# Keys' low part, value projection, weight casts and fillers placed anew around the fourth norm of an eight-core transformer kernel

## The chip, the cores and the metric

One Trainium2 chip, all eight NeuronCores. Each core computes one element of the batch and shares nothing with the others while it runs. A core has five engines with queues of their own: TensorE (PE, with its weight loads as PEld), VectorE (DVE), ScalarE (ACT), GpSimd (POOL) and SyncE (SP), which here only issues transfers. The metric is the device time of the slowest core in microseconds, so one late core is enough to set it.

## The reference, cut to what matters

Each core gets x (256 x 256) and a context of 77 x 256. Four residual blocks follow, each on a layer norm of x:

```python
x = x + L0_xattn(layernorm(x), ctx)   # cross attention, self attention, gelu FFN (256-1024-256), three own norms
x = x + L0_ffn(layernorm(x))          # fp8: quantize_e4m3(x) @ quantize_e4m3(weight).T in fp16, + bias
x = x + L1_xattn(layernorm(x), ctx)   # 16 heads of 16, keys and values from the context, boolean mask
x = x + L1_ffn(layernorm(x))          # 8 experts (256 x 256 each), two chosen per row by a router
```

The change touches the seam of the first three: the sum of x with the first block's last norm, the layer norm behind it and its quantisation to fp8 (fourth norm), and the keys and values of L1_xattn. These depend on the context alone and are computed early, in waiting time.

## The kernel before

Everything lies in SBUF. The 256 rows or 256 features are cut into two streams s = 0 and 1 of 128 each. Each stream has a ring of three PSUM banks, and two more banks (`obank`) take the attention outputs and the sum of the feed-forward block. Every engine walks through one list, `SCHEDULE` (line 140), and issues its own part of each phase; so the order in that list is the order in each engine's queue, and semaphores join them. A bank of the ring is given to each phase that fills one, in the order of the list (`JOBS`), and `free` makes TensorE wait until the phase three jobs back has been read.

Norms 0 to 6 stand in the list. A norm is `stats` and `aggr` (VectorE: mean and variance), `rstd` (GpSimd: (variance + eps) to the power -0.5, line 494) and `norm` (VectorE: Z). Norm 3 closes the feed-forward block: its Z is multiplied by rstd and added to X in `x_add` (line 841). Norm 4 is the fourth residual's input norm, transposed by TensorE (`z_fp8`, line 1141), cast to fp8 by VectorE (979) and to fp16 by ScalarE (691), multiplied with the fp8 weights (`ffn8`, line 1102 with `w8`), and added to X (986).

Around it stand phases of L1_xattn that need no x: `k` 2 (key projection; ScalarE rounds it to `q_hi`, line 603, and VectorE computes the rest as `q_lo`, line 858), `ks` 2 0 (TensorE spreads the heads by selection matrices: lines 1191 for the high part and 1196 for the low part, 78 columns each, then ScalarE copies to `Ks`), and `vproj` 2 (value projection, 1102, copied to `Vx`). ScalarE rounds the first four blocks of the expert weights at `rstd` 4 and the other four at `rstd` 5 (line 712). VectorE builds the fp16 copy of the fp8 weights in two parts, `w8_setup` 0 inside the second attention (lines 949 to 954) and `w8_setup` 1 ahead of norm 3 (956 to 962).

`KEEP_UP` (line 222) says how many filler matmuls (line 1092, on a constant tile `busy`, 256 columns, results never read) TensorE issues ahead of a phase, for stream 0 and stream 1. They stand in the queue ahead of the phase's wait.

The lines of the profile are those of the kernel before. In the changed kernel lines 1092, 1102, 1141, 1191, 1196 are 1094, 1104, 1143, 1198, 1203.

Of the kernel before, what the change touches and what calls it, by code (L numbers as in the profile page):

```python
# [40 lines left out]
STREAMS = (0, 1)  # L41
# [96 lines left out]
def layernorm(n):  # L138
    return [("stats", n), ("aggr", n), ("rstd", n), ("norm", n)]
# [5 lines left out]
    + layernorm(1) + [("z_t", 1)]  # L145
    + attention_phases(1)
    + layernorm(2) + [("z_t", 2), ("ffn1", 0), ("mask_setup",), ("ffn1", 1), ("w8_setup", 1), ("ffn2",)]
    + layernorm(3) + [("k", 2), ("ks", 2, 0), ("vproj", 2), ("x_add",)]
    + layernorm(4) + [("z_fp8",), ("ffn8",)]
    + layernorm(5) + [("z_t", 5)]  # L150
    + attention_phases(2)
    + layernorm(6) + [("z_t", 6), ("x_copy",), ("router",), ("route",), ("expert", 0), ("expert", 1), ("w_t",), ("expert", 2),
# [60 lines left out]
for _ph in SCHEDULE:  # L213
# [3 lines left out]
    for _s in STREAMS:  # L217
        for _e in jobs_of(_ph, _s):
# [6 lines left out]
    ('ot', 0, 1): (2, 0),  # L225
    ('ao_t', 0): (4, 0), ('z_t', 1): (13, 0), ('qk', 1): (8, 0), 
# [3 lines left out]
    ('ot', 2, 1): (3, 0), ('ao_t', 2): (5, 0), ('z_t', 6): (13, 0), ('router',): (1, 0),  # L230
}
# [1 line left out]
SIGNALS = ("stored", "bank_full", "dve_read", "act_read", "dve_step", "act_step", "pool_step", "hi_ready",  # L233
           "var_ready", "z_ready", "resid_ready", "x_biased", "negmax_ready", "pv_done", "o_full", "o_read_0", "o_read_1",
           "fp16_ready", "feat_rounded", "feat_split", "gelu_split", "logits_ready", "expl_ready", "weights_ready",
           "wt_full", "wt_copied", "bias_full")


class Counter:
# [34 lines left out]
def build(nc, x, ctx_in, mask0, mask1, mask1_t, weights, w8_t, cols, rows, router_t, router_b, b_experts,  # L274
          constants, out):
    ex = ExitStack()
    with ex:
# [267 lines left out]
        def _(eng):  # L545
# [6 lines left out]
            for ph in SCHEDULE:  # L552
# [124 lines left out]
                elif name == "ffn1":  # L677
                    for s in STREAMS:
                        if c.news("bank_full", s, JOB_OF[ph] + 1):
                            eng.wait_ge(sems["bank_full"][s], JOB_OF[ph] + 1)  # L680
                        b = bank[s][(JOB_OF[ph]) % RING]
                        for m in range(2):
                            f = FB // 2 * s + 2 * ph[1] + m
                            ins = a_.activation(gelu[s][:, 2 * ph[1] + m, :], b[:, m * S:(m + 1) * S], ACT.Gelu, bias=col[:, B_FI + f:B_FI + f + 1])
                            ins.then_inc(c.counted("act_read" if m == 1 else "act_step", s), 1)
                elif name == "z_fp8":
                    for s in STREAMS:
                        if c.unread(s, ph):
                            eng.wait_ge(*c.reader(s, ph))
                        a_.activation(absorb[s][:, 0:1], col[:, 0:1], ACT.Copy).then_inc(c.counted("act_step", s), 1)  # L690
                        a_.activation(fp16f[s][:, :, :], fp8f[s][:, :, :], ACT.Copy).then_inc(c.counted("fp16_ready", s), 1)
                elif name == "ffn8":
                    for s in STREAMS:
                        if c.news("bank_full", s, JOB_OF[ph] + 1):
                            eng.wait_ge(sems["bank_full"][s], JOB_OF[ph] + 1)
                        b = bank[s][(JOB_OF[ph]) % RING]
                        a_.activation(out16[s][:, :], b[:, 0:D], ACT.Copy).then_inc(c.counted("act_read", s), 1)
                elif ph == ("oproj", 0):

                    for i in range(SPLITS):  # L700
                        eng.wait_ge(w_in[W_COLS["fi" if i < SPLITS_FI else "fo"][2]], 16)
                        a_.activation(w_hi[:, split_cols(i)], w[:, split_cols(i, SPLIT_FIRST)], ACT.Copy).then_inc(ffn_hi_ready, 1)
                elif ph in (("rstd", 4), ("rstd", 5)):

                    for s in STREAMS:
                        if c.news("o_full", s, 1):
                            eng.wait_ge(sems["o_full"][s], 1)
                    first = ph[1] == 4
                    eng.wait_ge(w_in[W_COLS["ex0" if first else "ex2"][2]], 16 if first else 32)
                    for i in range(SPLITS_EX):  # L710
                        i += 0 if first else SPLITS_EX
                        a_.activation(w_hi[:, split_cols(i)], w[:, split_cols(i, SPLIT_FIRST)], ACT.Copy).then_inc(ex_hi_ready, 1)
                elif name == "x_copy":

                    for s in STREAMS:
                        if c.unread(s, ("z_t", 6)):
                            eng.wait_ge(*c.reader(s, ("z_t", 6)))
                        a_.activation(feat_hi[:, :, tile(s)], feat[:, :, tile(s)], ACT.Copy).then_inc(x_rounded, 1)

                    s = 1  # L720
                    if c.news("z_ready", s, Z_COUNT[6]):
                        eng.wait_ge(sems["z_ready"][s], Z_COUNT[6])
                    b = bank[s][JOB_OF["oproj", 2] % RING]
                    a_.activation(X[:, s, :], b[:, 0:D], ACT.Copy).then_inc(c.counted("act_read", s), 1)
                elif name == "route":
                    for s in STREAMS:
                        if c.news("logits_ready", s, 1):
                            eng.wait_ge(sems["logits_ready"][s], 1)
                        a_.activation(scr[s][:, 1, :], scr[s][:, 0, :], ACT.Exp).then_inc(c.counted("expl_ready", s), 1)
                elif name == "w_t":  # L730
                    for s in STREAMS:
                        eng.wait_ge(sems["wt_full"][s], 1)
                        a_.activation(wt[s][:, :], obank[s][0:NE, 0:P], ACT.Copy).then_inc(c.counted("wt_copied", s), 1)

        @block.vector
        def _(eng):
# [19 lines left out]
            for ph in SCHEDULE:  # L756
# [78 lines left out]
                elif name == "x_add":  # L835
                    eng.wait_ge(rstd_ready, rstd_count(3, 0))
                    for s in STREAMS:
                        eng.wait_ge(*c.own(s))
                        if c.news("x_biased", s, 1):
                            eng.wait_ge(sems["x_biased"][s], 1)  # L840
                        v.scalar_tensor_tensor(X[:, s, :], Z[:, s, :], rstd[:, s:s + 1], X[:, s, :], ALU.mult, ALU.add).then_inc(c.counted("dve_step", s), 1)
                elif name == "ctx":
                    eng.wait_ge(mask0_in, 16)
                    v.tensor_scalar(mask_rows[:, :], mask_rows[:, :], 1.0 / QSCALE, NEG, ALU.mult, ALU.max).then_inc(mask_ready, 1)
                elif name in ("q", "k", "qk"):
                    if ph == ("k", 0):

                        eng.wait_ge(mask_ready, 2)
# [95 lines left out]
                elif ph == ("w8_setup", 0):  # L944
# [7 lines left out]
                    setup(v.tensor_scalar(mag, raw8, FP8_MAX, -FP8_MAX, ALU.min, ALU.max))  # L952
                    setup(v.tensor_scalar(large, mag, 0.5, None, ALU.mult))
                    setup(v.tensor_copy(f8, large, saturate=False))
                elif ph == ("w8_setup", 1):
                    setup(v.tensor_copy(large, f8))
                    setup(v.tensor_scalar(large, large, 2.0, None, ALU.mult))
                    setup(v.tensor_tensor(large, large, small, ALU.subtract))
                    setup(v.tensor_tensor(mag, mag, mag, ALU.mult))
# [103 lines left out]
        def _(eng):  # L1063
# [55 lines left out]
            for ph in SCHEDULE:  # L1119
# [39 lines left out]
                elif name == "vproj":  # L1159
# [3 lines left out]
                    for s in STREAMS:  # L1163
                        b = free(s, ph)
                        for t in range(at["kt"]):
# [2 lines left out]
                            left = (lambda k: ctx_t[:, k, 0:NK]) if at["ctx"] else (lambda k: feat[:, k, tile(t)])  # L1168
                            last = project(o, left, lambda k: W(at["w"] + "v", k, s * P, (s + 1) * P))
                        fill(last, s, ph)  # L1170
                elif name in ("ks", "qs"):
                    a, key = ph[1], name == "ks"
                    wide = NKP if key and ATT[a]["ctx"] else S
# [292 lines left out]
```

## Time and profile before

| what | value |
| --- | --- |
| time, median of 3 runs | 142.13 us (142.10 to 142.25) |
| profiled execution | 142.29 us |
| its span, slowest core | 140.3 us |
| spans of the eight cores | 138.2 to 140.3 us |
| TensorE busy | 128.9 us (92%), 1012 matmuls |
| VectorE busy | 84.2 us (60%) |
| ScalarE busy | 61.9 us (44%) |
| GpSimd busy | 44.2 us (31%) |

A timeline row reads: start, duration, engine, line, operation, written tile <- read tiles, shapes, count, and in brackets the idle time ahead of it with what ended it. Neighbours of one kind are merged, and the end of a merged matmul row is modelled: a tail of some 0.16 to 0.28 us follows the last one, in which the next kind already runs. The distance from one row's start to the next is therefore the time that a group takes in the queue. Fillers count as busy, so 92% says nothing of useful work. The granted clock is a share of the 2.4 GHz level.

### The profile page before, as it was taken

How to read it: one execution, taken by the hardware profiler on the slowest of the kernel's cores; microseconds unless marked ns; L12 is line 12 of the kernel's file. 1: busy time of each engine (PE TensorE's matmuls, PEld its weight loads, DVE VectorE, ACT ScalarE, POOL GpSimd, SP SyncE). 2: the span in 40 equal slices, each digit the busy share in tenths (PEclk: the TensorE clock that was granted, in tenths of full speed). 3: DMA queues.
4: the chain of work that ended last, by engine and by line, in shares of the span. 5: the costliest groups of instructions: out<-in, count | busy, mean ns of one | idle time of the engine just before them, and what ended most of it. 6: DMA issues, size and time to landing. Idle time of an engine off the chain costs nothing. (4 is left out here: it accounts for less than half of the span.)

```text
span 140.3 us, 2678 instructions; the slowest of 8 cores (138.2 to 140.3 us)
## 1 busy us (share of the span) xinstructions
PE 128.9 (92%) x1012; PEld 106.2 (76%) x1012; DVE 84.2 (60%) x280; ACT 61.9 (44%) x141; POOL 44.2 (31%) x64
## 2 busy tenths in 40 slices
PE   6879989999979789999999997999999999999990
PEld 6759966587868666668799997998786668787760
DVE  2637384546225997824759999254287225779653
ACT  4343538587267258855427411693502661130100
POOL 8400740008999000000830002606000998340000
PEclk9999999999999999999999998699999999999999
DMA  4799998700000693000000000000000000000002
GB/s 111 163 369 253 345 342 272 266 12 0 0 0 0 177 327 100 5 0 0 0 5 0 0 0 2 5 0 0 0 0 5 2 0 0 0 5 0 0 0 75
DMA packets 3888, 9.96 MB, mean 71 GB/s; under 512 B 1231, under 2 KB 2212, under 8 KB 3236
## 3 DMA queue, kind: packets, MB, share of 16 engines
q1 hardware_dynamic: 3732, 9.78, 22.2%
q8 instruction: 8, 0.13, 0.3%
q10 hardware_dynamic: 144, 0.02, 0.2%
q14 instruction: 4, 0.03, 0.1%
HBM read 9.53 MB, written 0.26 MB: 70 GB/s over the span
## 5 line engine op out<-in xcount | busy, mean ns | idle before, releaser
L1092 PE MATMUL ring<-busy 128*128 128x256 f32 x178 | 29.8, 310 | 1.1 <-POOL busy L470 1.1
L1092 PEld LDWEIGHTS ring<-busy 128*128 128x128 f32 x178 | 25.1, 206 | 2.6 <-issue 1.2
L646 ACT ACTIVATE probs<-ring 77x512 f32<-77x512 f32 (+1 forms) x32 | 16.9, 594 | 6.5 <-PE ring L1262 6.4
L492 POOL TENSOR_TENSOR rstd<-ve,half_neg 128x1 f32<-128x1 f32 x6 | 3.3, 555 | 35.8 <-DVE ve L778 35.8
L507 POOL TENSOR_TENSOR w_lo<-w,w_hi 128x512 fp32r<-128x512 f32 x8 | 9.9, 1277 | 11.0 <-DVE mpad L902 11.0
L884 DVE TENSOR_REDUCE mxv<-ring 128x2 f32<-128x512 f32 x16 | 10.0, 685 | 3.4 <-PE ring L1227 3.4
L1196 PE MATMUL ring<-q_lo,sel 128*128 128x256 f32 (+1 forms) x48 | 9.7, 300 | 1.3 <-DVE q_lo L858 1.3
L603 ACT ACTIVATE q_hi<-ring,col 128x256 fp32r<-128x256 f32 (+1 forms) x12 | 4.9, 424 | 12.7 <-PE ring L1102 12.4
L858 DVE SCALAR_TENSOR_TENSOR q_lo<-ring,col,q_hi 128x256 fp32r<-128x256 f32 (+1 forms) x12 | 4.8, 418 | 8.8 <-ACT q_hi L603 8.7
L536 POOL TENSOR_TENSOR w_lo<-w,w_hi 128x512 fp32r<-128x512 f32 x8 | 9.9, 1282 | 0.0
L1191 PE MATMUL ring<-q_hi,sel 128*128 128x256 f32 (+1 forms) x48 | 9.4, 292 | 0.2 <-ACT q_hi L603 0.2
L494 POOL TENSOR_TENSOR rstd<-ve,half_neg 128x2 f32<-128x2 f32 x4 | 2.9, 714 | 21.2 <-DVE ve L786 21.2
L881 DVE TENSOR_REDUCE mxv<-ring 128x4 f32<-128x308 f32 x16 | 6.8, 472 | 4.1 <-PE ring L1224 4.0
L1196 PEld LDWEIGHTS ring<-q_lo,sel 128*128 128x128 f32 x48 | 7.4, 200 | 2.2 <-DVE q_lo L858 2.2
L1113 PE MATMUL obank<-probs,Vx 77*17 77x256 f32 (+1 forms) x128 | 8.5, 382 | 0.2 <-ACT probs L646 0.2
L1060 DVE SCALAR_TENSOR_TENSOR X<-ring,scr,X 128x256 f32<-128x256 f32 x16 | 6.7, 477 | 2.8 <-PE ring L1392 2.8
L1254 PE MATMUL ring<-Qs,Ks 64*77 64x256 f32 (+1 forms) x64 | 7.4, 307 | 0.5 <-DVE mxv L884 0.5
L1102 PE MATMUL ring<-feat,w 128*128 128x256 f32 x32 | 7.6, 386 | 0.1
L1191 PEld LDWEIGHTS ring<-q_hi,sel 128*128 128x128 f32 x48 | 7.1, 189 | 0.8 <-ACT q_hi L603 0.4
L1254 PEld LDWEIGHTS ring<-Qs,Ks 64*77 64x77 f32 (+1 forms) x64 | 4.3, 163 | 4.0 <-issue 3.5
L1262 PE MATMUL ring<-max_t,sel_max 64*77 64x256 f32 (+1 forms) x64 | 6.7, 281 | 0.3 <-DVE max_t L908 0.3
L1102 PEld LDWEIGHTS ring<-feat,w 128*128 128x128 f32 x32 | 5.8, 190 | 1.3 <-DMA w<-in_weights 0.3
(189 smaller groups left out, 282.4 us busy)
## 6 DMA issues: line engine op xcount, KB each, us to landing
w<-in_weights SPq DMA_DIRECT2D x4, 1024.0 KB, 11.3
w<-in_weights SPq DMA_DIRECT2D x6, 256.0 KB, 8.8
w<-in_weights SPq DMA_DIRECT2D x2, 768.0 KB, 13.8
row<-in_rows SPq DMA_DIRECT2D x1, 1408.0 KB, 10.6
X<-in_x SPq DMA_DIRECT2D x1, 256.0 KB, 3.0
w_raw<-in_w_t SPq DMA_DIRECT2D x1, 256.0 KB
out<-X SPq DMA_DIRECT2D x2, 128.0 KB, 1.8
ctx_raw<-in_ctx SPq DMA_DIRECT2D x1, 77.0 KB
```

The lines of the kernel that those rows point to most:

```text
L507: g.tensor_tensor(w_lo[:, split_cols(i)], w[:, split_cols(i, SPLIT_FIRST)], w_hi[:, split_cols(i)].bitcast(F32), ALU.subtract).then_inc(ex ...
L536: g.tensor_tensor(w_lo[:, split_cols(i)], w[:, split_cols(i, SPLIT_FIRST)], w_hi[:, split_cols(i)].bitcast(F32), ALU.subtract).then_inc(ff ...
L646: a_.activation(probs[s][0:np_, 2 * (gb % 2) + row_half(s, ph[3]), :], b[0:np_, :], ACT.Exp, scale=QSCALE).then_inc(c.counted("act_read", ...
L881: ins = v.tensor_reduce(mxv[s][:, :, j, p, :], scores[:, :, :, 0:NK], AX.X, ALU.max)
L884: ins = v.tensor_reduce(mxv[s][:, :, hp // 2, p, hp % 2], b[:, :].rearrange("p (t k) -> p t k", t=TT), AX.X, ALU.max)
L1060: v.scalar_tensor_tensor(X[:, s, :], b[:, h * D:(h + 1) * D], scr[s][:, 7, j:j + 1], X[:, s, :], ALU.mult, ALU.add).then_inc(c.counted("dv ...
L1092: mm(b[:, 0:2 * P], busy[:, 0:P], busy[:, :], start=True, stop=True)
L1102: last = mm(o, left(k), right(k), start=first and k == 0, stop=end and k == n - 1)
L1113: last = mm(obank[j][32 * g:32 * g + HD + 1, s * S:(s + 1) * S], Vx[a][s][0:np_, t, 4 * j + g, :], src, start=t == 0 and s == 0, stop=t == ...
L1191: mm(b[:, j * wide:(j + 1) * wide], sel[:, 2 * key, hp, :], q_hi[s][:, int(key), 0:wide], start=first and j == 0, stop=True, skip_group_ch ...
L1196: last = mm(b[:, j * wide:(j + 1) * wide], sel[:, 2 * key + 1, hp, :], q_lo[s][:, int(key), 0:wide], start=False, stop=True, skip_group_ch ...
L1254: mm(b[0:np_, h * S:(h + 1) * S], Ks[a][s][rows, 2 * j + h, t * P:t * P + np_], Qs[s][rows, 2 * j + h, :], start=a != 2 and h == 0, stop=T ...
```

## The change

Six edits. (1) In the list, `vproj` 2 moves ahead of `x_add`, and `ks` 2 0 behind `rstd` 4. (2) VectorE's low part of the keys (line 858) becomes a phase of its own, `k_lo`, behind `rstd` 4; ScalarE's high part stays. (3) ScalarE's casts of expert weights become phases `ex_hi` 0, behind `x_add` in the list, and `ex_hi` 1, behind `ffn8`. (4) The fillers: `k` 2 from 2 to 1, `ks` 2 0 from 4 to 0, `z_fp8` from 10 to 3, and five for each stream in a new place, behind the signal that the stream's sum with x is there (`x_summed`, a new semaphore). (5) The cast of line 956 moves from `w8_setup` 1 to `w8_setup` 0. (6) ScalarE's copy of one column ahead of each fp16 cast (line 690) goes.

```diff
--- before.py
+++ after.py
@@ -145,8 +145,8 @@
     + layernorm(1) + [("z_t", 1)]
     + attention_phases(1)
     + layernorm(2) + [("z_t", 2), ("ffn1", 0), ("mask_setup",), ("ffn1", 1), ("w8_setup", 1), ("ffn2",)]
-    + layernorm(3) + [("k", 2), ("ks", 2, 0), ("vproj", 2), ("x_add",)]
-    + layernorm(4) + [("z_fp8",), ("ffn8",)]
+    + layernorm(3) + [("k", 2), ("vproj", 2), ("x_add",), ("ex_hi", 0)]
+    + [("stats", 4), ("aggr", 4), ("rstd", 4), ("k_lo",), ("ks", 2, 0), ("norm", 4), ("z_fp8",), ("ffn8",), ("ex_hi", 1)]
     + layernorm(5) + [("z_t", 5)]
     + attention_phases(2)
     + layernorm(6) + [("z_t", 6), ("x_copy",), ("router",), ("route",), ("expert", 0), ("expert", 1), ("w_t",), ("expert", 2),
@@ -225,7 +225,7 @@
     ('ot', 0, 1): (2, 0),
     ('ao_t', 0): (4, 0), ('z_t', 1): (13, 0), ('qk', 1): (8, 0), 
     ('ot', 1, 1): (4, 0), ('ao_t', 1): (5, 0), ('z_t', 2): (13, 0), ('ffn1', 0): (7, 0),
-    ('k', 2): (2, 0), ('ks', 2, 0): (4, 0), ('z_fp8',): (10, 0), ('ffn8',): (11, 0), ('z_t', 5): (28, 0), ('q', 2): (5, 0),
+    ('k', 2): (1, 0), ('x_add',): (5, 5), ('vproj', 2): (2, 0), ('z_fp8',): (3, 0), ('ffn8',): (11, 0), ('z_t', 5): (28, 0), ('q', 2): (5, 0),
     ('mt', 2, 0): (2, 0), ('mt', 2, 1): (3, 0), ('ot', 2, 0): (1, 0),
     ('ot', 2, 1): (3, 0), ('ao_t', 2): (5, 0), ('z_t', 6): (13, 0), ('router',): (1, 0),
 }
@@ -233,7 +233,7 @@
 SIGNALS = ("stored", "bank_full", "dve_read", "act_read", "dve_step", "act_step", "pool_step", "hi_ready",
            "var_ready", "z_ready", "resid_ready", "x_biased", "negmax_ready", "pv_done", "o_full", "o_read_0", "o_read_1",
            "fp16_ready", "feat_rounded", "feat_split", "gelu_split", "logits_ready", "expl_ready", "weights_ready",
-           "wt_full", "wt_copied", "bias_full")
+           "wt_full", "wt_copied", "bias_full", "x_summed")
 
 
 class Counter:
@@ -687,7 +687,6 @@
                     for s in STREAMS:
                         if c.unread(s, ph):
                             eng.wait_ge(*c.reader(s, ph))
-                        a_.activation(absorb[s][:, 0:1], col[:, 0:1], ACT.Copy).then_inc(c.counted("act_step", s), 1)
                         a_.activation(fp16f[s][:, :, :], fp8f[s][:, :, :], ACT.Copy).then_inc(c.counted("fp16_ready", s), 1)
                 elif name == "ffn8":
                     for s in STREAMS:
@@ -700,12 +699,12 @@
                     for i in range(SPLITS):
                         eng.wait_ge(w_in[W_COLS["fi" if i < SPLITS_FI else "fo"][2]], 16)
                         a_.activation(w_hi[:, split_cols(i)], w[:, split_cols(i, SPLIT_FIRST)], ACT.Copy).then_inc(ffn_hi_ready, 1)
-                elif ph in (("rstd", 4), ("rstd", 5)):
+                elif name == "ex_hi":
 
                     for s in STREAMS:
                         if c.news("o_full", s, 1):
                             eng.wait_ge(sems["o_full"][s], 1)
-                    first = ph[1] == 4
+                    first = ph[1] == 0
                     eng.wait_ge(w_in[W_COLS["ex0" if first else "ex2"][2]], 16 if first else 32)
                     for i in range(SPLITS_EX):
                         i += 0 if first else SPLITS_EX
@@ -838,11 +837,14 @@
                         eng.wait_ge(*c.own(s))
                         if c.news("x_biased", s, 1):
                             eng.wait_ge(sems["x_biased"][s], 1)
-                        v.scalar_tensor_tensor(X[:, s, :], Z[:, s, :], rstd[:, s:s + 1], X[:, s, :], ALU.mult, ALU.add).then_inc(c.counted("dve_step", s), 1)
+                        v.scalar_tensor_tensor(X[:, s, :], Z[:, s, :], rstd[:, s:s + 1], X[:, s, :], ALU.mult, ALU.add).then_inc(c.counted("x_summed", s), 1)
                 elif name == "ctx":
                     eng.wait_ge(mask0_in, 16)
                     v.tensor_scalar(mask_rows[:, :], mask_rows[:, :], 1.0 / QSCALE, NEG, ALU.mult, ALU.max).then_inc(mask_ready, 1)
-                elif name in ("q", "k", "qk"):
+                elif name in ("q", "k", "qk") and ph != ("k", 2) or name == "k_lo":
+
+                    if name == "k_lo":
+                        ph = ("k", 2)
                     if ph == ("k", 0):
 
                         eng.wait_ge(mask_ready, 2)
@@ -952,8 +954,8 @@
                     setup(v.tensor_scalar(mag, raw8, FP8_MAX, -FP8_MAX, ALU.min, ALU.max))
                     setup(v.tensor_scalar(large, mag, 0.5, None, ALU.mult))
                     setup(v.tensor_copy(f8, large, saturate=False))
+                    setup(v.tensor_copy(large, f8))
                 elif ph == ("w8_setup", 1):
-                    setup(v.tensor_copy(large, f8))
                     setup(v.tensor_scalar(large, large, 2.0, None, ALU.mult))
                     setup(v.tensor_tensor(large, large, small, ALU.subtract))
                     setup(v.tensor_tensor(mag, mag, mag, ALU.mult))
@@ -1168,6 +1170,11 @@
                             left = (lambda k: ctx_t[:, k, 0:NK]) if at["ctx"] else (lambda k: feat[:, k, tile(t)])
                             last = project(o, left, lambda k: W(at["w"] + "v", k, s * P, (s + 1) * P))
                         fill(last, s, ph)
+                elif name == "x_add":
+
+                    for s in STREAMS:
+                        eng.wait_ge(sems["x_summed"][s], 1)
+                        keep_up(s, ph, free(s, ("ks", 2, 0)))
                 elif name in ("ks", "qs"):
                     a, key = ph[1], name == "ks"
                     wide = NKP if key and ATT[a]["ctx"] else S
```

TensorE's queue from the end of the feed-forward block to the fp8 product, before (q_hi, q_lo: parts of the keys; w,ctx_t: value projection; Z: norm 4):

```order
L1092 MATMUL ring<-busy 128x256 x2
L1102 MATMUL ring<-ctx_t,w 128x78 x4
L1092 MATMUL ring<-busy 128x256 x4
L1191 MATMUL ring<-q_hi,sel 128x78 x4
L1196 MATMUL ring<-q_lo,sel 128x78 x4
L1191 MATMUL ring<-q_hi,sel 128x78 x4
L1196 MATMUL ring<-q_lo,sel 128x78 x4
L1102 MATMUL ring<-w,ctx_t 77x128 x4
L1092 MATMUL ring<-busy 128x256 x10
L1141 MATMUL ring<-const,Z 128x128 x4
L1092 MATMUL ring<-busy 128x256 x11
L1102 MATMUL ring<-w,fp16f 128x256 x4
```

The same place in the changed kernel:

```order
L1094 MATMUL ring<-busy 128x256
L1104 MATMUL ring<-ctx_t,w 128x78 x4
L1104 MATMUL ring<-w,ctx_t 77x128 x4
L1094 MATMUL ring<-busy 128x256 x10
L1198 MATMUL ring<-q_hi,sel 128x78 x4
L1203 MATMUL ring<-q_lo,sel 128x78 x4
L1198 MATMUL ring<-q_hi,sel 128x78 x4
L1203 MATMUL ring<-q_lo,sel 128x78 x4
L1094 MATMUL ring<-busy 128x256 x3
L1143 MATMUL ring<-const,Z 128x128 x4
L1094 MATMUL ring<-busy 128x256 x11
L1104 MATMUL ring<-w,fp16f 128x256 x4
```

The value projection and the ten fillers have moved ahead of the sixteen selections. The ten are the new ones of `x_add`; the first five wait for stream 0's sum and the second five for stream 1's.

ScalarE's queue at the same place, before:

```order
L624 ACTIVATE Ks_0<-ring 128x312
L624 ACTIVATE Ks_1<-ring 128x312
L613 ACTIVATE Vx_0<-ring 77x8x16
L613 ACTIVATE Vx_1<-ring 77x8x16
L712 ACTIVATE w_hi<-w 128x512 x4
L690 ACTIVATE absorb<-col 128x1
L691 ACTIVATE fp16f<-fp8f 128x256
```

and in the changed kernel:

```order
L613 ACTIVATE Vx_0<-ring 77x8x16
L613 ACTIVATE Vx_1<-ring 77x8x16
L711 ACTIVATE w_hi<-w 128x512 x4
L624 ACTIVATE Ks_0<-ring 128x312
L624 ACTIVATE Ks_1<-ring 128x312
L690 ACTIVATE fp16f<-fp8f 128x256 x2
```

The four casts of expert weights now stand ahead of the key copies and not between the value copies and the fp16 casts.

## Rows read from the trace of the kernel before

**Rows 1.** Cores: span and mean granted clock.

```profile
core 2: 140.3 us, clock 0.988
...
core 6: 138.4 us, clock 1.000
core 7: 140.0 us, clock 0.988
```

**Rows 2.** Windows of core 2: length, PE, PEld, DVE, ACT, POOL busy, clock, DMA.

```profile
85.00:86.00 1.00, 0.49 (x5) 0.49 (x5) 1.00 (x5) 0.00 (x0) 0.32 (x1) 1.00 0.00 0
...
86.40:90.00 3.60, 3.60 (x20) 3.60 (x20) 1.86 (x11) 1.64 (x6) 1.81 (x3) 0.53 0.01 2
...
46.50:51.00 4.50, 3.38 (x33) 2.74 (x34) 4.50 (x12) 1.43 (x4) 0.00 (x0) 1.00 0.91 279
```

**Rows 3.** Timeline of core 2, TensorE.

```profile
84.20 0.53 PE L1191 MATMUL ring<-q_hi,sel 128*128 128x78 f32 x4
...
90.59 0.60 PE L1141 MATMUL ring<-const,Z 128*128 128x128 f32 x4
...
96.37 0.82 PE L1141 MATMUL ring<-const,Z 128*128 128x128 f32 x4
```

**Rows 4.** Timeline of core 6, TensorE.

```profile
82.16 0.40 PE L1092 MATMUL ring<-busy 128*128 128x256 f32 x2
82.39 1.01 PE L1102 MATMUL ring<-ctx_t,w 128*128 128x78 f32 x8
83.20 0.72 PE L1092 MATMUL ring<-busy 128*128 128x256 f32 x4
83.76 0.53 PE L1191 MATMUL ring<-q_hi,sel 128*128 128x78 f32 x4
85.07 0.64 PE L1196 MATMUL ring<-q_lo,sel 128*128 128x78 f32 x4 [0.78 <-DVE q_lo L858]
...
86.43 1.08 PE L1102 MATMUL ring<-w,ctx_t 128*77 128x128 f32 x8
87.26 1.44 PE L1092 MATMUL ring<-busy 128*128 128x256 f32 x10
88.54 0.65 PE L1141 MATMUL ring<-const,Z 128*128 128x128 f32 x4
...
94.51 0.82 PE L1141 MATMUL ring<-const,Z 128*128 128x128 f32 x4
95.09 0.84 PE L1092 MATMUL ring<-busy 128*128 128x256 f32 x5
```

**Rows 5.** Timeline of core 6, VectorE, GpSimd and ScalarE.

```profile
82.86 0.76 DVE L771 BATCH_NORM_STATS2 stats<-obank 128x6 f32<-128x256 f32 x2
...
84.17 0.71 POOL L494 TENSOR_TENSOR rstd<-ve,half_neg 128x2 f32<-128x2 f32 x1 [13.31 <-DVE ve L786]
84.73 0.49 DVE L858 SCALAR_TENSOR_TENSOR q_lo<-ring,col,q_hi 128x78 fp32r<-128x78 f32 x2
85.14 0.87 DVE L841 SCALAR_TENSOR_TENSOR X<-Z,rstd,X 128x256 f32<-128x256 f32 x2
...
86.81 0.27 DVE L786 TENSOR_SCALAR ve<-mv 128x1 f32<-128x1 f32 x2
...
87.72 2.18 ACT L712 ACTIVATE w_hi<-w 128x512 fp32r<-128x512 f32 x4
87.96 0.73 DVE L802 TENSOR_SCALAR Z<-X,mv,rstd 128x256 f32<-128x256 f32 x2 [0.88 <-POOL rstd L494]
...
89.90 0.40 ACT L691 ACTIVATE fp16f<-fp8f 128x256 f16<-128x256 fp8e4 x1
```

**Rows 6.** Timeline of core 2, second attention and fp8 weights.

```profile
58.60 0.76 DVE L916 COPY o_t<-obank 128x256 f32<-128x256 f32 x2
...
60.11 0.66 PE L1285 MATMUL ring<-const,o_t 128*128 128x128 f32 x4
...
79.14 0.42 DVE L956 CAST w_large<-w_f 128x512 f32<-128x512 fp8e4 x1
```

## The prediction

> **What bounds the kernel now.** I looked at the cores first, since the time is that of the slowest. Core 2 needs 140.3 us at a mean granted clock of 0.988, core 6 138.4 us at 1.000; five of the eight cores read 0.988, cores 2 and 7 among them [rows 1]. The program and its shapes are the same, so the clock alone is a term of 1.4 us or more. The windows of core 2 show where: 1.00 up to 86 us, then 0.53 over the 3.6 us from 86.40 to 90.00, that is the lower level, 1.2 GHz, for about 3.4 us [rows 2]. No other slice of the page's clock line falls.
>
> What TensorE did before the fall: wide fillers until about 84.1 us, four narrow selection matmuls of 78 columns (line 1191), 0.78 us of idleness, twelve more narrow ones, and the fall came within the last of them or just behind [rows 3, 4]. All cores do the same here, some fall and some don't. To price the fall I line up core 2 and core 6 at the first selection: 84.20 and 83.76 us. The transposes of the fifth norm then start at 96.37 and 94.51 us [rows 3, 4], so 12.17 us against 10.75 us: the fall costs 1.42 us. To the end of the span the same difference is 56.10 against 54.64, or **1.46 us**.
>
> On core 6, where nothing falls, I read the engines side by side. VectorE works without a gap from the statistics of norm 3 to the variance of norm 4: statistics at 82.86, the low part of the keys at 84.73, sums with x at 85.14, variance ready from 86.81, and Z of norm 4 at 87.96 [rows 5]. TensorE needs that low part at 85.07, and from then on runs without a gap to 88.54, the transposes of norm 4 [rows 4]. Z's first half takes about 0.46 us to reach TensorE (94.51 is the start of the next transposes, which waited for a Z of the same kind), so it is there near 88.42. TensorE and VectorE reach this point nearly together. Whatever makes only one of them earlier gains about 0.1 us.
>
> **The change, step by step, in core 6's time.** VectorE first.
>
> One cast of the fp8 weights leaves the queue ahead of the statistics of norm 3. It lasts 0.42 us with a spacing of about 0.45 [rows 6], and VectorE works back to back there, so the statistics start at 82.41 instead of 82.86. TensorE's last product for the first stream is long done by then; the second stream's ends near 82.3 (its successor starts at 82.16 [rows 4]) and its statistics begin 0.38 us behind the first. The whole 0.45 counts. The cast now stands in the second attention, ahead of the copy of the head outputs, which started at 58.60 and lasted 0.76. It moves to 59.05 and ends at 59.81, and the transposes that read it begin at 60.11 [rows 6]. It costs nothing while these 0.3 us of cover last, and up to 0.15 us if they were absent.
>
> The low part of the keys (two operations, 0.49 us together) leaves the place between the power of norm 3 and the sums. The power started at 84.17 and takes 0.71, so at 83.72 it ends at 84.43. The sums follow about 0.04 us behind it, at **84.47 instead of 85.14**, 0.67 us earlier [rows 5]. From there the variance comes at 86.14, the power runs from 86.55 to 87.25, Z starts at 87.29 and could be transposed from 87.75. The low part stands behind the variance, 0.19 us behind its start, at 86.33 to 86.82, inside the 0.88 us that VectorE waits for the power. It costs nothing there.
>
> Now TensorE. One filler fewer moves the key projection from 82.39 to 82.27. It takes 0.81 to its successor, so the value projection stands at 83.08 and its slot ends at 83.91 (0.83, from 86.43 to 87.26 [rows 4]). Then TensorE waits for the first sum, 0.46 us behind 84.47, at 84.93. The value projection's modelled end is 83.08 + 1.08 = 84.16, so the trace would show an idle time of 0.77 us, about as long as the one it replaces. Five fillers for each stream follow. A filler is 0.12 in long runs and about 0.14 in short ones (0.84 us for five with the tail of 0.28 [rows 4]); ten take 1.36, to 86.29. The four high selections take 0.45 (1.36 us for twelve, 85.07 to 86.43), to 86.74. The first low part is ready for TensorE 0.34 us behind its start, at 86.67, just in time. Twelve more selections end at 88.09, three fillers at 88.49: **the transposes start at 88.49 instead of 88.54**, although Z was ready at 87.75. TensorE ends last here, and what VectorE gained is given back to it.
>
> ScalarE: the four casts of expert weights start at 87.72 and hold the fp16 cast back until 89.90 [rows 5]. In the new order they stand behind the value copies, start about 84.5 and end about 86.7, ahead of the first key copy, which waits for selections that end at 87.2. Two small copies of a column go too. The fp16 cast then comes right behind the fp8 one, and only the eleven fillers stand between the transposes and the next product. Core 2 shows that case, since there the transposes came later: 90.59 to 96.37 is 5.78 us, where core 6 needs 5.97 [rows 3, 4]. That is 0.19 us. The source of these casts is long loaded, as the page has no transfers in that stretch.
>
> Sum: 0.05 + 0.19 = **0.24 us** with no fall of the clock, from 0 (fillers 0.02 slower) to 0.8 + 0.19 = 1.0 us if TensorE could keep up with VectorE's 87.75. I stay near the low end, since it is worked out from TensorE's own rows.
>
> **The clock** decides the rest. The wide value projection now stands ahead of the idle time and ten wide fillers between it and the sixteen narrow selections, where before narrow, idle and narrow followed on each other for 2.7 us. A stretch with more idle time but mostly wide work lies in the second attention, 46.50 to 51.00 us: TensorE is busy 3.38 of 4.50 us there, and the granted clock is 1.00 [rows 2]. The new stretch resembles that one more than the old. I expect no core to fall. The slowest core is then core 2 without its fall, 140.3 - 1.46 = 138.84, less 0.24 gives 138.6. The profiled execution took 142.29 us for a span of 140.3, so 1.99 lie around it, and the median of the runs is 0.16 below the profiled one: 138.6 + 1.99 - 0.16 = **140.4 us**.
>
> One rule of the Trainium skill speaks against this. The page TensorE: Matmul & The Clock Gate, section PE-mode transpose, says that transposes do not count as activity for the clock as matmuls do. By that rule the selections are followed by three fillers and four transposes that don't help, where before eight wide products and ten fillers stood, and a fall behind them would give the 141.9 us of the second case below. No row here separates transposes from matmuls, so the rule adds to that case's chance and not to the sum.
>
> **The cases.**
> A, no core falls and TensorE ends last: 140.4 us, chance 0.64.
> B, TensorE keeps up with VectorE: its fillers run in waiting time, so gains come to 1.0 us instead of 0.24, 139.7 us, chance 0.08. Against it: the ten fillers can't start before the sums.
> C, at least one of eight cores still falls, around the new idle time or behind the selections. For it: the idle time is as long as before, there are as many selections, and where five of eight cores fell, a small chance left on each is a large one for the slowest. It costs as much as now, 1.46: 141.9 us, chance 0.21. Half of it lies more than 0.2% below 142.13.
> D, the slower side: the clock falls early, at the idle time behind the value projection. Then the sixteen narrow selections run at the lower level, which stretches the light work, and the lower level holds for a second spell of the same length. Price twice 1.46: 140.4 + 2.9 = 143.3 us, chance 0.07. It decides from the point where the fall comes ahead of line 1198's first selection; today it comes behind nearly all of them.
>
> **The numbers.** The prediction is A's. The range goes from B's 139.7 to just above C's, 142.0, and leaves out D and the upper tail of C. What a measurement can tell from no change is about 0.2%, 0.28 us. Faster by more: A, B and half of C, 0.82. Within: the other half of C, 0.11. Slower: D, 0.07.
>
> **What would show it.** Granted clock 1.000 on all cores and spans within 0.7 us of each other (C and D: a window near 0.5 after 85 us). Sums with x 0.67 us earlier against the last product of the feed-forward block. The low parts inside VectorE's wait for the second power. Idle time of about 0.8 us ahead of the first filler of line 1094, released by X. No idle time ahead of the transposes, which start some 0.7 us behind Z. The four casts ending before the first key copy, and the fp16 cast without a wait behind them. The prediction is wrong in its main step if a core falls, and in its small one if the transposes wait for Z.

## The result, and the profile after

The changed kernel took **140.91 us** in the median of four runs (140.48 to 141.14), the kernel before 142.19 in the same comparison. The ratio is **0.9894, with a 95% interval of 0.9868 to 0.9921**: 1.06% faster, some 1.5 us. A second comparison (the sixth experiment) gave 0.9889 [0.9858, 0.9920]. A ratio counts only executions without a die that lagged behind at a lower clock and within 1.5% of the fastest of their kernel, so a median over all executions can lie higher than the ratio says.

The cores first, as before [rows 1]. The profiled execution took 140.48 us:

```profile
core 0: 138.3 us, clock 0.998
...
core 2: 138.5 us, clock 1.000
...
core 5: 138.6 us, clock 1.000
...
core 7: 138.3 us, clock 0.994
```

The eight spans lie between 138.2 and 138.6 us. Before, five of them stood at 140.0 to 140.3, with a clock of 0.988. The 0.994 of core 7 is no fall within the work. Its windows show the low level only behind 136 us, where TensorE has no instruction left and only the output is stored:

```profile
136.00:138.00 2.00, 0.00 (x0) 0.00 (x0) 0.00 (x0) 0.00 (x0) 0.00 (x0) 0.67 0.37 131
```

(Columns as in [rows 2].) The stretch that read 0.53 on core 2 before [rows 2] reads, on the same core now:

```profile
86.40:90.00 3.60, 3.60 (x34) 3.60 (x33) 2.26 (x13) 1.66 (x4) 2.23 (x3) 1.00 0.02 7
```

TensorE is busy for the whole 3.60 us in both kernels, so its busy time hides the fall. What differs is the count behind it, 20 matmuls before and 34 now, and the granted clock, 0.53 and 1.00. The page's clock line, 40 slices of the slowest core, of the kernel before and then of the changed one, says it at a glance:

```profile
PEclk9999999999999999999999998699999999999999
```

```profile
PEclk9999999999999999999999999999999999999999
```

The order of the work around the fourth norm, in the timeline of core 5 (the last product of the feed-forward block first; I call its start F, here 82.44 us, and give all other places as distances from it, since F itself differs between cores):

```profile
82.44 0.28 PE L1368 MATMUL obank<-w_hi,q_lo 128*128 128x256 f32 x1
...
83.53 1.04 PE L1104 MATMUL ring<-w,ctx_t 128*77 128x128 f32 x8
...
84.78 2.18 ACT L711 ACTIVATE w_hi<-w 128x512 fp32r<-128x512 f32 x4
84.87 0.88 DVE L840 SCALAR_TENSOR_TENSOR X<-Z,rstd,X 128x256 f32<-128x256 f32 x2
...
85.41 1.45 PE L1094 MATMUL ring<-busy 128*128 128x256 f32 x10 [0.84 <-DVE X L840]
...
86.70 0.53 PE L1198 MATMUL ring<-q_hi,sel 128*128 128x78 f32 x4
86.75 0.51 DVE L860 SCALAR_TENSOR_TENSOR q_lo<-ring,col,q_hi 128x78 fp32r<-128x78 f32 x2
86.97 0.69 POOL L494 TENSOR_TENSOR rstd<-ve,half_neg 128x2 f32<-128x2 f32 x1 [2.13 <-DVE ve L785]
...
87.70 0.73 DVE L801 TENSOR_SCALAR Z<-X,mv,rstd 128x256 f32<-128x256 f32 x2 [0.44 <-POOL rstd L494]
...
88.46 0.60 PE L1094 MATMUL ring<-busy 128*128 128x256 f32 x3
...
88.90 0.60 PE L1143 MATMUL ring<-const,Z 128*128 128x128 f32 x4
...
89.78 0.76 ACT L690 ACTIVATE fp16f<-fp8f 128x256 f16<-128x256 fp8e4 x2 [0.68 <-DVE fp8f L981]
...
94.68 0.82 PE L1143 MATMUL ring<-const,Z 128*128 128x128 f32 x4
```

Read against [rows 4, 5]. VectorE makes the sums with x at F + 2.43, where an unfallen core of before makes them at F + 3.11. The low part of the keys (line 860) lies in VectorE's wait for GpSimd's power, of which 0.44 us stay idle. TensorE then idles 0.84 us and is full from there on. Its transposes start at F + 6.46, which is 1.20 us behind the start of Z (87.70), and nothing stands in their brackets: TensorE had no gap ahead of them. ScalarE's four casts end near 86.96 and its fp16 cast waits for nothing but the fp8 cast.

The distances over all cores, for the two kernels:

| from F, us | transposes of norm 4 | fp8 product | transposes of norm 5 | end of span |
| --- | --- | --- | --- | --- |
| before, cores without the fall (3, 4, 6) | 6.50 | 8.30 | 12.47 | 56.4 |
| before, cores with it (0, 1, 2, 5, 7) | 8.00 to 8.12 | 9.84 | 13.85 to 13.90 | 57.8 to 58.2 |
| after, all eight | 6.45 | 8.20 | 12.23 | 56.1 to 56.4 |

So of the 1.64 us that a fallen core gains up to the fifth norm (13.87 to 12.23), 1.40 are the clock and 0.24 the other edits.

### The profile page after: what moved, and what is told of

Its sections match the earlier page's. It is cut to its first block, busy times and chain, and to the rows that moved or that the text cites. A ratio compares the mean times of both kernels' runs of the same rounds, so it can differ in the third digit from the quotient of the medians.

```text
span 138.6 us, 2673 instructions; the slowest of 8 cores (138.2 to 138.6 us)
## 1 busy us (share of the span) xinstructions
PE 127.8 (92%) x1010; PEld 105.2 (76%) x1010; DVE 83.6 (60%) x280; ACT 62.0 (45%) x139; POOL 44.1 (32%) x64
## 4 chain that ended last, share of the span: by engine, by line
PE 64%; DVE 22%; ACT 4%; POOL 3%; issue 3%; DMA 3%; DVEq 0%; POOLq 0%
PE ring L1104 9%; PE ring L1094 8%; PE ring L1395 6%; PE obank L1115 5%; PE ring L1203 4%; DVE mxv L886 4%; PE ring L1198 4%; PE ring L1261 3%; DVE stats L770 3%; PE ring L1231 3%; PE ring L1399 3%; DMA X<-in_x 3%; PE ring L1269 3%; PE ring L1143 2%; PE ring L1292 2%
```

## The experiments

Eight kernels, in two sets of four; each set shared its runs of the kernel before, which had medians of 142.59 and 142.47. My theory was that the clock is worth nearly all of it, and that TensorE's own queue, not VectorE's, sets what is left. The rivals: that the new order gives the gain, and the clock follows from it or is a side effect; that fillers behind the sums are not needed; that the moves which cost nothing by my working are what pays.

**1. Only the clock.** The kernel before, with ten fillers for four in the gap between narrow selections; the order is left as it was.

```diff
-    ... ('ks', 2, 0): (4, 0), ...
+    ... ('ks', 2, 0): (10, 0), ...
```

> The kernel before with one number changed: ten fillers ahead of the first key selections where there were four, so that the 0.78 us in which TensorE waited for the low part of the keys are filled with wide matmuls. Order of work, casts and VectorE's queue stay. Theory 1, the gain of the change is the clock that no longer falls: no core falls before the end of the work, spans 138.3 to 139.0 us, time about 141.1 us (140.91 plus the 0.24 us that the new order gives by itself). Theory 2, the gain is the earlier chain of VectorE and the earlier casts: the time stays at 142.1 us, and where cores no longer fall the time moves by less than 0.3 us.

Measured: ratio **0.9915 [0.9897, 0.9933]**. The slowest core of its profile, TensorE:

```profile
82.87 0.28 PE L1361 MATMUL obank<-w_hi,q_lo 128*128 128x256 f32 x1
...
84.03 1.44 PE L1092 MATMUL ring<-busy 128*128 128x256 f32 x10
85.30 0.53 PE L1191 MATMUL ring<-q_hi,sel 128*128 128x78 f32 x4
...
89.36 0.65 PE L1141 MATMUL ring<-const,Z 128*128 128x128 f32 x4
...
95.34 0.82 PE L1141 MATMUL ring<-const,Z 128*128 128x128 f32 x4
```

The idle 0.78 us is gone, and the transposes stand at F + 6.49 and F + 12.47: exactly the places of an unfallen core of before. No core falls in any of the six executions (lowest mean clock 0.993). Six fillers more in one table entry are thus worth 0.85% of the change's 1.06 to 1.11%, about 1.2 us of 1.5. The intervals overlap, so the share of four fifths is rough. The order of the work has no part in this gain.

**2. The changed order without its fillers behind the sums.**

```diff
-    ... ('k', 2): (1, 0), ('x_add',): (5, 5), ('vproj', 2): (2, 0), ...
+    ... ('k', 2): (1, 0), ('vproj', 2): (2, 0), ...
```

> The changed kernel without the ten fillers behind the sums with x. TensorE is then idle from the first four selections to the low part of the keys, about 84.9 to 87.1 us. Theory 1: the clock falls on most cores, in 85 to 88 us, and costs about 1.5 us: 142.2 to 142.6 us; on a core that doesn't fall the transposes of norm 4 stand where they stood, since the low part at 87.1 sets them and not the fillers. Theory 2, the fillers only keep TensorE back: no fall, the transposes 0.3 us or more earlier, 140.6 us.

Measured: **1.0125 [1.0078, 1.0172]**, slower than the kernel before. All eight cores fall in the profiled execution, and 47 of the 48 in all six. Windows of the slowest, core 6:

```profile
88.00:89.90 1.90, 1.37 (x12) 1.26 (x12) 1.45 (x10) 1.09 (x3) 0.69 (x1) 0.97 0.00 0
89.90:93.30 3.40, 3.40 (x17) 3.40 (x17) 1.28 (x6) 1.12 (x4) 1.51 (x2) 0.50 0.01 2
93.30:96.70 3.40, 3.40 (x18) 3.12 (x17) 0.70 (x2) 1.43 (x4) 0.00 (x0) 0.51 0.02 5
96.70:100.00 3.30, 3.30 (x30) 3.28 (x30) 1.96 (x11) 1.85 (x5) 1.41 (x2) 1.00 0.00 0
```

It stays low for 6.8 us, twice what core 2 of before shows [rows 2]. On cores 1, 2, 3, 5 and 7 the transposes of norm 5 come at F + 13.70 to 13.82, that is 1.5 us behind the changed kernel's 12.23, as the expectation had it. On cores 0, 4 and 6 they come at F + 15.13 to 15.31, 2.9 to 3.1 us behind. I had expected one low spell and 142.2 to 142.6 us; the median is 144.06. In the profiled execution three cores have two spells, and the slowest core counts. (Part of the profiled execution's own 145.15 us is an earlier short fall on core 6, near 10 us, which puts its F at 84.36.) On core 2 the fall comes late:

```profile
85.46 0.61 PE L1198 MATMUL ring<-q_hi,sel 128*128 128x78 f32 x4 [1.39 <-DVE X L840]
86.60 0.64 PE L1203 MATMUL ring<-q_lo,sel 128*128 128x78 f32 x4 [0.53 <-DVE q_lo L860]
...
88.40 0.81 PE L1143 MATMUL ring<-const,Z 128*128 128x128 f32 x4
88.86 2.69 PE L1094 MATMUL ring<-busy 128*128 128x256 f32 x11
```

Its transposes of norm 4 still stand where the changed kernel has them (F + 6.45). On core 0 the clock is low from 87.0 us, and the next four selections take 1.08 us for core 2's 0.64:

```profile
87.09 1.08 PE L1203 MATMUL ring<-q_lo,sel 128*128 128x78 f32 x4 [0.53 <-DVE q_lo L860]
```

So the ten fillers cost nothing: without them TensorE waits in their place, 1.39 and then 0.53 us on core 2, and arrives at the same time. They are what the clock hangs on.

**3. VectorE's cast put back ahead of the statistics of norm 3**, in the changed kernel.

```diff
     w8_setup 0:
-        setup(v.tensor_copy(large, f8))
     w8_setup 1:
+        setup(v.tensor_copy(large, f8))
```

> The changed kernel with the one fp8 weight cast back in its old place, between the feed-forward block and the statistics of norm 3. Theory 1, VectorE sets the start of the sums, and TensorE hangs on them by fillers and low part: sums, low part and transposes all 0.45 us later, idle time ahead of the first filler 1.3 us in place of 0.84, time 141.35 us without a fall. Theory 2, TensorE was late by 0.7 us anyway, so that 0.45 us of VectorE are hidden: 140.9 us.

Measured: **0.9939 [0.9918, 0.9960]**, against the changed kernel's 0.9894: about 0.6 us lost, within the intervals the 0.45 expected. The trace is sharper. Core 5:

```profile
82.93 0.28 PE L1368 MATMUL obank<-w_hi,q_lo 128*128 128x256 f32 x1
...
85.80 0.88 DVE L840 SCALAR_TENSOR_TENSOR X<-Z,rstd,X 128x256 f32<-128x256 f32 x2
...
86.33 1.45 PE L1094 MATMUL ring<-busy 128*128 128x256 f32 x10 [1.28 <-DVE X L840]
...
89.83 0.60 PE L1143 MATMUL ring<-const,Z 128*128 128x128 f32 x4
```

Everything from the sums on is 0.44 to 0.45 us later (F + 2.87 for 2.43, F + 6.90 for 6.45, F + 12.68 for 12.23 at norm 5), and the idle time is 1.28 for 0.84. In the new order TensorE is full behind the sums, but it starts when VectorE lets it. Even with 1.28 us of idleness all eight traced cores read 1.00 in this stretch. The ratio rests on three of six executions (141.53 to 141.84 us). Each of the other three has a core at 0.976 or lower: the traced one took 149.81 us because core 4 was low from about 12 to 33 us, far ahead of this stretch, and for 144.53 and 145.97 no trace shows where the fall lay.

**4. ScalarE's weight casts back behind the last selections**, in the changed kernel.

```diff
-    ... ("x_add",), ("ex_hi", 0)]
+    ... ("x_add",)]
-    ... ("ks", 2, 0), ("norm", 4), ...
+    ... ("ks", 2, 0), ("ex_hi", 0), ("norm", 4), ...
```

> The changed kernel with the first four expert weight casts of ScalarE behind the key copies and ahead of the fp16 casts. Theory 1, worked out in the changed kernel's time: the second key copy ends at 89.10, four casts take 2.18, so the fp16 cast starts near 91.25 instead of 89.78 and the fp8 product near 91.7 instead of 90.65: 1.05 us later, 142.0 us. Theory 2, the casts were worth only the 0.19 us that the kernel before showed between its cores: 141.1 us.

Measured: **0.9967 [0.9941, 0.9993]**. Core 5:

```profile
89.00 0.60 PE L1143 MATMUL ring<-const,Z 128*128 128x128 f32 x4
89.08 2.18 ACT L711 ACTIVATE w_hi<-w 128x512 fp32r<-128x512 f32 x4
91.16 0.71 ACT L690 ACTIVATE fp16f<-fp8f 128x256 f16<-128x256 fp8e4 x2
91.62 0.77 PE L1104 MATMUL ring<-w,fp16f 128*128 128x256 f16 x4 [0.72 <-ACT fp16f L690]
```

The transposes hold their place, and then TensorE runs out of fillers and waits 0.72 us for the fp16 cast. The product stands at F + 9.08 (8.20 with the casts early), norm 5 at F + 13.15, 0.92 us later; 1.05 was expected. So the casts' place is worth 0.9 us in the new order, though it was worth 0.2 in the old one (5.78 us instead of 5.97 from norm 4 to norm 5), where they start 0.85 us sooner, at F + 5.68 for 6.53 here. This edit is needed by the others rather than a gain of its own.

**5. Two edits on the kernel before**: the wide fillers of the first experiment, and VectorE's cast moved into the second attention. If the order beyond that is worth nothing, this equals the change.

```diff
-    ... ('ks', 2, 0): (4, 0), ...
+    ... ('ks', 2, 0): (10, 0), ...
...
     w8_setup 0:
+        setup(v.tensor_copy(large, f8))
     w8_setup 1:
-        setup(v.tensor_copy(large, f8))
```

> The kernel before with two edits: ten fillers ahead of the first key selections, and the one fp8 weight cast moved into the second attention. Nothing else is moved: low part of the keys, value projection, expert weight casts and the copies ahead of the fp16 casts stay as before. Theory 1, in either order TensorE and VectorE stand in one chain through the low part of the keys, and the 0.45 us of the cast are all that shortens it: 0.45 us below the kernel with ten fillers alone (ratio 0.9915), so 0.9883, about 140.7 us, no more than 0.2 us from the changed kernel. Theory 2, the new order with the low part inside the wait for the power is needed for the gain: 141.3 us, no better than with the fillers alone.

Measured: **0.9907 [0.9877, 0.9937]**. The selections, transposes and products of core 0, F being 82.01:

```profile
82.01 0.28 PE L1361 MATMUL obank<-w_hi,q_lo 128*128 128x256 f32 x1
...
88.27 0.60 PE L1141 MATMUL ring<-const,Z 128*128 128x128 f32 x4
...
90.08 0.87 PE L1102 MATMUL ring<-w,fp16f 128*128 128x256 f16 x4
...
94.25 0.82 PE L1141 MATMUL ring<-const,Z 128*128 128x128 f32 x4
```

Norm 4 at F + 6.26, the fp8 product at F + 8.07, norm 5 at F + 12.24. The last is the changed kernel's place to 0.01 us. I had expected norm 4 to gain the whole 0.45 of the cast; it gained 0.25, since TensorE was the later of the two from there. The traced execution has no fall here. Of its seven others, 142.16 us has a core at 0.988, and 145.23 us, which is not in the ratio, one at 0.976, so the fall may not be quite gone. What the change's remaining edits do to the time up to norm 5 sums to nothing: they put the transposes 0.2 us later and take the same 0.2 off behind them.

**6. The changed kernel again**, for the kernels of the second set.

> The changed kernel again, beside the others of this call on the same chip. Ratio to the kernel before 0.987 to 0.992, last product of the feed-forward block to the transposes of norm 4 6.46 us, as in its first profile, to the transposes of norm 5 12.24 us.

Measured: **0.9889 [0.9858, 0.9920]**, with distances 6.45, 8.20 and 12.23, as in the first profile, and no fall on any of the eight cores of the traced execution. The ratio rests on three of six executions (140.63 to 141.10 us); the median of all six was 142.14. The others, untraced, took 143.18 and 143.52 us with one core at 0.988 each, and 154.59 us with the four cores of one die at 0.83 to 0.86.

**7. The high selections split off**, in the changed kernel. All eight high selections stand right behind the value projection, where TensorE otherwise idles; the low ones stay where they were. The fillers behind the sums write a bank of `ffn8` instead of one of the selections'.

```diff
-    ... ("vproj", 2), ("x_add",), ("ex_hi", 0)]
+    ... ("vproj", 2), ("ks_hi", 2, 0), ("x_add",), ("ex_hi", 0)]
...
-keep_up(s, ph, free(s, ("ks", 2, 0)))
+keep_up(s, ph, free(s, ("ffn8",)))
+elif name == "ks_hi":
+    for s in STREAMS:
+        b = free(s, ("ks", 2, 0))
...
+        for hp in range(NHP):
+            mm(b[:, hp * NKP:(hp + 1) * NKP], sel[:, 2, hp, :], q_hi[s][:, 1, 0:NKP],
+               start=hp == 0, stop=True, skip_group_check=True)
...
-for j, hp in enumerate(hps):
+for j, hp in enumerate(hps) if ph != ("ks", 2, 0) else ():
```

> The changed kernel with the key selections cut in two: all eight high ones stand right behind the value projection, in TensorE's wait for the sums, and only the eight low ones behind the ten fillers. The fillers go to another bank. Theory 1, TensorE ends last ahead of norm 4's transposes by the selections that stand behind the low part: the low part is there at 87.10, eight selections take 0.9 and three fillers 0.44, so the transposes start near 88.45 instead of 88.90 (in the first profile's time), still 0.3 us behind Z, and the time falls by 0.45 us, to 140.45 us. Theory 2, Z or the banks set that start: no change. A fall of the clock, if the narrow work ahead of the sums brings one, would cost 1.5 us: 142 us.

Measured: **0.9870 [0.9846, 0.9894]**. Core 1:

```profile
82.91 0.28 PE L1376 MATMUL obank<-w_hi,q_lo 128*128 128x256 f32 x1
...
84.79 1.06 PE L1184 MATMUL ring<-q_hi,sel 128*128 128x78 f32 x8
85.86 1.45 PE L1094 MATMUL ring<-busy 128*128 128x256 f32 x10
...
87.55 1.09 PE L1211 MATMUL ring<-q_lo,sel 128*128 128x78 f32 x8 [0.24 <-DVE q_lo L860]
...
88.91 0.60 PE L1143 MATMUL ring<-const,Z 128*128 128x128 f32 x4
```

Norm 4 at F + 6.00 and norm 5 at F + 11.78, 0.45 us sooner each, as expected. The eight high selections now run in TensorE's idle time: no bracket is left at the fillers behind them. No core falls in any of the six executions.

**8. The same with fewer fillers** ahead of the transposes and ahead of the fp8 product.

```diff
-    ... ('z_fp8',): (3, 0), ('ffn8',): (11, 0), ...
+    ... ('z_fp8',): (1, 0), ('ffn8',): (7, 0), ...
```

> As the kernel with the selections cut in two, with one filler instead of three ahead of norm 4's transposes and seven instead of eleven ahead of the fp8 product. Theory 1: the transposes start with Z's arrival near 88.2, 0.7 us earlier than in the changed kernel, the fp16 cast is ready 1.3 us behind them and the product follows at 1.35 instead of 1.75 us behind their start, so 1.1 us in all: 139.8 us. Theory 2, eleven fillers were hidden behind the fp8 and fp16 casts: no more than 0.5 us, 140.4 us. If the thinner filling lets the clock fall: 141.3 us or more.

Measured: **0.9826 [0.9800, 0.9853]**, median 139.84 us. It is faster than both the kernel before and the changed kernel, than the latter by about 0.9 us. Core 2:

```profile
82.02 0.28 PE L1376 MATMUL obank<-w_hi,q_lo 128*128 128x256 f32 x1
...
87.25 0.73 DVE L801 TENSOR_SCALAR Z<-X,mv,rstd 128x256 f32<-128x256 f32 x2 [0.45 <-POOL rstd L494]
...
87.77 0.71 PE L1143 MATMUL ring<-const,Z 128*128 128x128 f32 x4
...
89.15 0.71 PE L1104 MATMUL ring<-w,fp16f 128*128 128x256 f16 x4
...
93.18 0.82 PE L1143 MATMUL ring<-const,Z 128*128 128x128 f32 x4
```

Z starts at F + 5.23, where the changed kernel has it too (5.26). The transposes come 0.52 us behind it instead of 1.20, norm 5 at F + 11.17 over the cores for 12.23. VectorE and GpSimd do what they did; the whole 1.06 us (1.1 expected) was TensorE's own queue: 0.45 of it the selections of the seventh experiment, 0.61 the six fillers taken out here (11.78 to 11.17 at norm 5). The transposes now stand nearly as close behind Z as those of norm 5 do (0.47 us), so little is left to gain in TensorE's queue ahead of them, and VectorE and GpSimd set their time. No core falls in any of the six executions.

Taken together: in the eight traces of kernels that have ten wide fillers between the feed-forward block and the low selections (the changed kernel twice, and six variants), all 64 cores read 1.00 from 80 to 134 us. In the two traces of kernels that don't, the kernel before and the second experiment, 13 of 16 cores fall there.

## Why the prediction was right, and where a term missed

The time came out at 140.91 for a predicted 140.4, in the range, and on the side that had 0.82. It was case A. Step by step:

- **The fall on core 2 costs 1.42 us to norm 5, 1.46 to the end, and no core falls after.** Right in the price, and in the traces right in the rest. The cores of before differ by 1.40 us up to norm 5 over all eight, and the first experiment, which takes the fall away and nothing else, gave 0.85%, 1.2 us. In seven executions of the changed kernel, 56 cores, the lowest mean clock is 0.993, a value that a low level behind the last matmul gives (the seventh experiment's core 2 reads 0.993 so). Of the 28 executions of the kernel before that count in the two later sets, 27 have a core at 0.988 or less. But the 143.18 and 143.52 us of the sixth experiment, which the ratio doesn't count, are 2.3 and 2.7 us above the 140.84 of the three that it counts. Their one core at 0.988 reads like one low spell, though it costs more than this fall does. No trace shows where it lay, so that a core now and then still falls here stays open.
- **Sums with x 0.67 us earlier.** Measured 0.68, F + 2.43 for 3.11. The part of the cast in it, 0.45, is shown by the third experiment (0.44).
- **Idle time 0.77 us ahead of the fillers.** Measured 0.84.
- **TensorE ends last; transposes of norm 4 gain 0.05.** Measured 0.05. Case B fell: Z is 1.20 us ahead of them by start, as in the working (the 0.7 us among the signs counts from Z's arrival), and the eighth experiment shows directly that they could come 0.52 us behind it.
- **ScalarE's casts out of the way, 0.19; sum 0.24.** Up to norm 5 measured 0.24. The tables of distances say a little less at the end of the span, where the changed kernel's 56.26 on average stands against 56.4, so some 0.15 arrives. The two small copies that went show in no row: core 2 of before needs the same 5.78 us from norm 4 to norm 5 with them as the changed kernel (12.23 - 6.45) without. What I had not seen is that the new order needs these casts early (0.9 us, fourth experiment).
- **The cast's new place costs nothing.** Right: F is at 81.94 to 82.44 over the eight cores, 81.79 to 82.47 before.
- **Case C's rule.** Three wide fillers and four transposes stand behind the selections, and no traced core fell there. The Trainium skill (TensorE: Matmul & The Clock Gate, PE-mode transpose) says that transposes do not count as activity, by which I had raised C. No run here separates a transpose from another matmul, so the rule is neither borne out nor refuted.
- **Case D.** It didn't happen in the changed kernel, but a second spell exists. Without the fillers (second experiment) three cores had a second low spell, at twice the price, 2.9 to 3.1 us, where the case said 2.9. The condition that I had set for it, a fall ahead of the first selection, was too narrow. On core 0 the fall came in the idle time behind the first four selections, at F + 4.5, and on cores 4 and 6 among the last of the sixteen, at F + 5.5 and F + 5.4. The five cores that fell at F + 5.7 or later had one spell. So an early fall went with a second spell, as the case had it; why the second one came is not shown.

**The term that was mis-sized** is the last one, from the span to the median time: 138.6 + 1.99 - 0.16. The profiled execution followed the sum closely: 138.6 us of span, as computed, 1.88 around it, 140.48 in all. But the other three executions had slowest cores of 138.7, 139.2 and 139.2 us, so the median lies 0.43 above the profiled execution, where I had put it 0.16 below as for the kernel before. F itself varies: by 0.5 us among the eight cores of one execution, and in the first experiment's profile from 82.2 to 82.87. While cores fall, the slowest is one that fell. Without a fall it is whichever comes late to F, and the change left F where it was. One execution of the kernel before shows how much that can be: all its cores read 1.000, and its slowest still took 140.3 us, the time 142.26. The base had the same looseness: 142.13 was the low end of the kernel before, which gave 142.59 and 142.47 later. The ratio, in which both cancel, was predicted as 140.4 / 142.13 = 0.9878 and measured 0.9894 and 0.9889.

## What to carry to other kernels

When some cores of one program show a mean clock of 0.988 and others 1.000, find the stretch first and try wide fillers in it before moving any work: here six fillers more in one table entry gave about four fifths of what the whole change gave. Once the clock holds, look from the start of the producer (Z) to the start of its reader: if TensorE has no idle time ahead of the reader, its own queue, fillers included, is the path, and what the other engines gain is lost until that queue is thinned (1.06 us here). A core's fall is a chance, but on eight cores the slowest one counts: in the two later sets 99 of 240 cores of the kernel before read 0.988 or less, but 29 of 30 executions had at least one such core.

## What the runs showed of the hardware that I had not expected

- The same work at the same distances falls on some cores and not on others, and at different places. Of the kernel before, up to six of the eight cores read 0.988 or less, a different set in each execution, and in one execution none. In the second experiment the fall comes 4.5 us behind F on core 0, 5.4 on core 6 and 6.7 on core 2, though all wait and work alike. The Trainium skill (TensorE: Matmul & The Clock Gate, Part 1: The HAM clock gate) says that the monitor's window is free-running and doesn't reset when a kernel starts. These traces fit that, as nothing in the program tells the cores apart, but they don't show it.
- Idle time alone does not bring the fall. The changed kernel idles 0.84 us ahead of its sixteen narrow selections, the kernel of the third experiment 1.28, the kernel before 0.78 among them. The first two have ten wide fillers between idleness and selections, and no traced core of theirs fell at this place; the last has none there and fell on five cores of eight. With the fillers gone and 1.39 + 0.53 us idle, eight of eight fell. All fillers tried have 256 columns, so no run shows whether their width matters or only that TensorE works there.
- The low level held for about 3.4 us in a piece (0.53 over 3.60 us before) and cost 1.4 to 1.5 us. On three cores of the second experiment it held for 6.8 us, and cost 2.9 to 3.1.
